# Score matmuls of a transformer block with two key tiles at once, one in each half of the array's rows

**Trace summary.** How to read it: one execution, slowest core, us unless ns; L and a number is a source line. 1 busy time by engine, 2 the same in 40 slices (tenths; PEclk the granted TensorE clock), 3 DMA queues, 4 the chain that set the end, 5 groups by cost and what they waited for, 6 DMA issues and landing times.

```text
span 918.7 us, 13962 instructions; the slowest of 8 cores (911.2 to 918.7 us)
## 1 busy us (share of the span) xinstructions
PE 841.5 (92%) x4328; PEld 409.7 (45%) x4328; DVE 433.7 (47%) x643; ACT 630.9 (69%) x792; POOL 195.2 (21%) x207
## 2 busy tenths in 40 slices
PE   4899999987779999999999999989798989999997
PEld 1334444542434545455454554544344434444442
DVE  3347475465456464754647546454344341143222
ACT  2765757541358788888888888889774626767664
POOL 0214051332121222312223122221214130030200
PEclk9999999998889999999999999999899999999999
DMA  8994004210111100311001110020260000021022
GB/s 260 279 333 188 1 10 54 61 34 0 12 46 47 47 1 1 60 46 47 1 1 58 47 47 1 1 70 1 92 229 1 1 23 1 1 92 58 36 92 92
DMA packets 17206, 56.76 MB, mean 62 GB/s; under 512 B 2032, under 2 KB 3312, under 8 KB 16624
## 3 DMA queue, kind: packets, MB, share of 16 engines
q1 hardware_dynamic: 17136, 55.88, 19.7%
HBM read 42.24 MB, written 13.63 MB: 61 GB/s over the span
## 4 chain that ended last, share of the span: by engine, by line
PE 76%; DVE 9%; issue 6%; ACT 4%; DMA 4%; POOL 0%; DVEq 0%; SPq 0%; ACTq 0%; POOLq 0%
PE ps L883 12%; PE ps L901 12%; PE ps L789 10%; PE ps L834 9%; PE ps L851 6%; PE ps L911 5%; PE ps L775 5%; PE ps L776 5%; DVE QZ L1239 3%; DMA stg<-u 3%; PE ps L802 2%; PE ps L745 2%; PE ps L756 2%; PE ps L737 2%; PE ps L860 2%
## 5 line engine op out<-in xcount | busy, mean ns | idle before, releaser
L1034 ACT ACTIVATE pt<-ps,small 128x1024 bf16<-128x1024 f32 x320 | 323.5, 1025 | 92.0 <-PE ps L883 85.5
L973 ACT ACTIVATE hb<-ps,cols 128x512 bf16<-128x512 f32 x256 | 172.8, 687 | 83.9 <-PE ps L776 82.9
L883 PE MATMUL ps<-QZ,KM 128*128 128x512 bf16 (+1 forms) x640 | 180.2, 364 | 5.2 <-ACT pt L1034 5.0
L901 PE MATMUL ps<-pt,V 128*128 128x512 bf16 (+3 forms) x640 | 172.6, 352 | 7.7 <-DVE attn L1297 6.7
L1410 POOL TENSOR_TENSOR pt<-pt,cb 128x256 bf16<-128x256 bf16 x128 | 85.7, 674 | 390.7 <-ACT pt L1034 388.7
L834 PE MATMUL ps<-yb,wqk 128*128 128x512 bf16 x512 | 149.2, 388 | 6.4 <-DVE small L1273 3.6
L901 PEld LDWEIGHTS ps<-pt,V 128*128 128x128 bf16 x640 | 62.4, 99 | 77.4 <-issue 16.3
L883 PEld LDWEIGHTS ps<-QZ,KM 128*128 128x128 bf16 x640 | 61.7, 100 | 66.1 <-issue 18.8
L789 PE MATMUL ps<-hb,u2b 128*128 128x512 bf16 x256 | 75.4, 379 | 2.5 <-ACT hb L973 2.2
L789 PE MATMUL ps<-hb,u2c 128*128 128x512 bf16 x256 | 75.4, 379 | 2.0 <-ACT hb L973 1.6
L834 PEld LDWEIGHTS ps<-yb,wqk 128*128 128x128 bf16 x512 | 49.4, 99 | 56.1 <-issue 13.8
(11 more groups left out here) (102 smaller groups left out, 859.4 us busy)
## 6 DMA issues: line engine op xcount, KB each, us to landing
x<-x SPq DMA_DIRECT2D x16, 512.0 KB, 13.0
out<-x SPq DMA_DIRECT2D x32, 256.0 KB, 2.1
stg<-u SPq DMA_DIRECT2D x10, 512.0 KB, 12.0
stg<-v SPq DMA_DIRECT2D x10, 512.0 KB, 11.6
wst<-wq SPq DMA_DIRECT2D x8, 512.0 KB, 4.5
wst<-wk SPq DMA_DIRECT2D x8, 512.0 KB, 5.3
wst<-wv SPq DMA_DIRECT2D x8, 512.0 KB, 7.5
wos<-wo SPq DMA_DIRECT2D x8, 512.0 KB, 5.3
```

What stands on the lines that cost most here:

```text
L883: mm = e.matmul(ps[:, 2 * sl + j, lo:TC], KM[s][:, 128 * kt:128 * (kt + 1)], QZ[s][:, h, TC * c + lo:TC * (c + 1)], start=True, stop=True)
L901: mm = e.matmul(ps[:, b, lo:TC], V[gr % 2][:, kt, pr, 64 * h:64 * h + 128], pt[:, i % 4, j, lo:TC], start=(kt == 0), stop=(kt == 4 * c + 3 ...
L973: e.activation(HB[F][:, g % 4, :], ps[:, g % 3, :], AF.Gelu_apprx_tanh, bias=cols[:, C_B1 + fc:C_B1 + fc + 1]).then_inc(*gelu.made(F, g))
L1034: e.activation(pt[:, i % 4, :, lo:TC], ps[:, 2 * sl:2 * sl + 2, lo:TC], AF.Exp, bias=nbias[:, col:col + 1], scale=0.125).then_inc(*expo.ma ...
```

**Starting point.**

| what | value |
| --- | --- |
| time, median of 3 runs | 950.17 us (920.73 to 1041.84) |
| the profiled execution, its own time | 920.36 us |
| its span (slowest core; all cores) | 918.7 us (911.2 to 918.7) |
| granted TensorE clock, mean of a core | 0.985 to 0.991 |
| TensorE busy | 92% of the span |
| ScalarE busy | 69% |
| VectorE busy | 47% |
| GpSimd busy | 21% |
| DMA | 62 GB/s in the mean |

**Reference program.**

```python
def ffn(x):      # U1 1024x256, V1 256x4096, U2 4096x256, V2 256x1024
    return gelu(x @ U1 @ V1 + b1) @ U2 @ V2 + b2
def attn(x):     # 16 heads of 64, 2048 positions
    q, k, v = x @ Q_w + Q_b, x @ K_w + K_b, x @ V_w + V_b
    logits = einsum('bqhd,bkhd->bhqk', q, k) / sqrt(64)
    scores = softmax(where(causal, -1e5, logits))
    return einsum('bhqk,bkhd->bqhd', scores, v) @ O_w + O_b
x = x + 0.5 * ffn(layernorm(x))
x = x + attn(layernorm(x))
x = x + 0.5 * ffn(layernorm(x))
```

**Change tried.** The zero-padded queries go. QN holds the queries of both heads as the projection gives them, on all 128 partitions; QX holds the same with the two heads' partitions exchanged, copied by two DMAs for each chunk of 512. Of the keys the even tiles are written to KE, the odd ones to a small buffer KO, and from there two DMAs for each chunk write them to KX with the heads exchanged. The first matmul of a step takes the head's own 64 partitions of KE and QN, the second takes the other 64 partitions of KX and QX, so that the two stand in the two halves of the array's rows and contract over 64 each. The two results go to two PSUM banks as before. VectorE writes the queries with one instruction in place of two and the keys with two in place of one; GpSimd's zero fills are gone. A step waits in addition for the exchanged copies.

```diff
@@ -78,7 +78,6 @@
     put(1, 9, ("keep",))
     put(1, 20, ("ones", 0))
     put(2, 18, ("ones", 1))
-    put(2, 20, ("zeros", 1))
     put(3, 1, ("firstw",), ("loadqk", 0, 0), ("loadqk", 0, 1), ("loadvb", 0), ("loadcf",))
     for c in range(1, NCH):
         for m in range(NM):
@@ -167,7 +166,6 @@
 
 
     yield "handover",
-    yield "zeros", 0
     yield from q_group(bk, 0, 0)
     for m in range(NM):
         yield "v2", 1, 3, m, (5, 3, 4, 0, 1, 2)[m % 6]
@@ -471,7 +469,7 @@
     R_X, R_YB, R_AT = region(64 * KB), region(32 * KB), region(32 * KB)
     R_V, R_QK, R_PT, R_W = region(24 * KB), region(24 * KB), region(8 * KB), region(16 * KB)
     R_SQ, R_RS, R_VAR = region(8 * KB), region(4 * KB), region(4 * KB)
-    R_C = region(5 * KB)
+    R_C, R_KO = region(5 * KB), region(512)
 
     x = at("x", [NCH, NM, TC], F32, R_X)
     yb = at("yb", [NCH, NM, TC], BF16, R_YB)
@@ -499,8 +497,13 @@
     qm1 = at("qm", [2, 2, TC], BF16, R_QK + 8 * KB)
 
     V = [at(f"V{i}", [16, 2, 192], BF16, R_V + 12 * KB * i) for i in range(2)]
-    QZ = [at(f"QZ{i}", [2, S], BF16, R_QK + 12 * KB * i) for i in range(2)]
-    KM = [at(f"KM{i}", [S], BF16, R_QK + 12 * KB * i + 8 * KB) for i in range(2)]
+
+
+    QN = [at(f"QN{i}", [S], BF16, R_QK + 12 * KB * i) for i in range(2)]
+    QX = [at(f"QX{i}", [S], BF16, R_QK + 12 * KB * i + 4 * KB) for i in range(2)]
+    KE = [at(f"KE{i}", [S // 256, 128], BF16, R_QK + 12 * KB * i + 8 * KB) for i in range(2)]
+    KX = [at(f"KX{i}", [S // 256, 128], BF16, R_QK + 12 * KB * i + 10 * KB) for i in range(2)]
+    KO = [at("KO0", [2, 128], BF16, R_C + 2 * KB + 384), at("KO1", [2, 128], BF16, R_KO)]
     pt = at("pt", [4, 2, TC], BF16, R_PT)
     wqk = at("wqk", [2, NM, 128], BF16, R_W)
     wvb = at("wvb", [NM, 256], BF16, R_W + 4 * KB)
@@ -531,6 +534,8 @@
     l_x = [[signal(f"landed_x{c}{i}", 16) for i in range(4)] for c in range(NCH)]
     l_st = [signal(f"landed_stage{i}", 16) for i in range(NST)]
     l_w = [signal(f"landed_w{i}", 16) for i in range(2)]
+    l_qx = [signal(f"exchanged_q{i}", 16) for i in range(2)]
+    l_kx = [signal(f"exchanged_k{i}", 16) for i in range(2)]
     l_wo = [signal(f"landed_wo{i}", 16) for i in range(3)]
     l_keep = [signal(f"kept{i}", 16) for i in range(4)]
     l_out = signal("landed_out", 16)
@@ -650,6 +655,23 @@
         def loadcf():
             e.dma_start(sel[:, :, :], d_cf).then_inc(*l_cf.made())
 
+        def q(p, ch, k, b):
+            if k < NM - 1:
+                return
+            s, csl = sc(p), slice(TC * ch, TC * (ch + 1))
+            w.wait_ge(*emptied.at("q", p, ch))
+            for h in range(2):
+                e.dma_start(QX[s][64 - 64 * h:128 - 64 * h, csl], QN[s][64 * h:64 * h + 64, csl]
+                            ).then_inc(*l_qx[s].made(p, ch, h))
+
+        def k(p, ch, k, b, by):
+            if k < NM - 1:
+                return
+            w.wait_ge(*free("k", p, ch))
+            for h in range(2):
+                e.dma_start(KX[sc(p)][64 - 64 * h:128 - 64 * h, 2 * ch:2 * ch + 2, :],
+                            KO[ch % 2][64 * h:64 * h + 64, :, :]).then_inc(*l_kx[ch % 2].made(p, ch, h))
+
         def loado(m):
             if m < 3:
                 w.wait_ge(*av.at(LAST[5]))
@@ -675,7 +697,7 @@
                 w.wait_ge(*emptied.at("v2", F, c, m))
                 e.dma_start(d_out[c, :, m, :], x[:, c, m, :]).then_inc(*l_out.made(c, m))
 
-        parts = dict(begin=begin, loadw=loadw, loadx=loadx, loadv2=loadv2, keep=keep, firstw=firstw,
+        parts = dict(q=q, k=k, begin=begin, loadw=loadw, loadx=loadx, loadv2=loadv2, keep=keep, firstw=firstw,
                      loadqk=loadqk, loadwv=loadwv, loadvb=loadvb, loadcf=loadcf, loado=loado,
                      reload=reload, turn=turn, v2=v2)
         for what, *tile in order():
@@ -878,11 +900,15 @@
                 w.wait_ge(*expo.at(i - 2))
             w.wait_ge(*emptied.at("q", p, 3))
             w.wait_ge(*free("k", p, 3))
-            for j in range(2):
-                kt = 2 * r + j
-                mm = e.matmul(ps[:, 2 * sl + j, lo:TC], KM[s][:, 128 * kt:128 * (kt + 1)],
-                              QZ[s][:, h, TC * c + lo:TC * (c + 1)], start=True, stop=True)
-            mm.then_inc(*score.made(i))
+            w.wait_ge(*l_qx[s].at(p, 3, 1))
+            for ch in (2, 3):
+                w.wait_ge(*l_kx[ch % 2].at(p, ch, 1))
+
+            q = slice(TC * c + lo, TC * (c + 1))
+            own, other = slice(64 * h, 64 * h + 64), slice(64 - 64 * h, 128 - 64 * h)
+            e.matmul(ps[:, 2 * sl, lo:TC], KE[s][own, r, :], QN[s][own, q], start=True, stop=True)
+            e.matmul(ps[:, 2 * sl + 1, lo:TC], KX[s][other, r, :], QX[s][other, q], start=True, stop=True
+                     ).then_inc(*score.made(i))
 
         def do_av(i):
             p, c, h, r, n, it = STEPS[i]
@@ -1009,9 +1035,13 @@
             if k < NM - 1 or by != "ACT":
                 return
             w.wait_ge(*product.at("k", p, ch))
-            w.wait_ge(*filled.at("zeros", 1, 1))
             w.wait_ge(*l_cols.at())
-            e.activation(KM[sc(p)][:, TC * ch:TC * (ch + 1)], ps[:, b, :], AF.Identity,
+            if ch >= 2:
+                w.wait_ge(*l_kx[ch % 2].at(p, ch - 2, 1))
+            halves = ps[:, b, :].rearrange("p (t a f) -> p t a f", a=2, f=128)
+            e.activation(KE[sc(p)][:, 2 * ch:2 * ch + 2, :], halves[:, :, 0, :], AF.Identity,
+                         bias=cols[:, C_KB + p:C_KB + p + 1])
+            e.activation(KO[ch % 2][:, :, :], halves[:, :, 1, :], AF.Identity,
                          bias=cols[:, C_KB + p:C_KB + p + 1]).then_inc(*emptied_s.made("k", p, ch))
 
         def bound(p):
@@ -1208,9 +1238,9 @@
 
         def qk_free(p):
 
-            if p < 2:
-                w.wait_ge(*filled.at("zeros", sc(p), 1))
-            else:
+            if p == 1:
+                w.wait_ge(*down.at(1, NCH * NF - 1))
+            elif p > 1:
                 w.wait_ge(*score.at(LAST[p - 2]))
 
         def square(p, j, ch, pieces):
@@ -1224,8 +1254,8 @@
                 w.wait_ge(*product.at("norm", p, j - 1, ch))
             else:
                 w.wait_ge(*product.at("norm", p - 1, 1, ch))
-            for r, src in pieces:
-                mul = e.tensor_tensor((nsq_a if p else nsq_b)[r, n % 4, :], src, src, OP.mult)
+            for o, src in pieces:
+                mul = e.tensor_tensor((nsq_a if p else nsq_b)[:, n % 4, o], src, src, OP.mult)
             mul.then_inc(*squared.made("qk", p, j, ch))
 
         def q(p, ch, k, b):
@@ -1234,24 +1264,30 @@
             s, csl = sc(p), slice(TC * ch, TC * (ch + 1))
             w.wait_ge(*product.at("q", p, ch))
             qk_free(p)
-            for h in range(2):
-                r = slice(64 * h, 64 * h + 64)
-                out = e.tensor_scalar(QZ[s][r, h, csl], ps[r, b, :], cols[r, C_QB + p:C_QB + p + 1], None, OP.add)
-            out.then_inc(*emptied.made("q", p, ch))
+            e.tensor_scalar(QN[s][:, csl], ps[:, b, :], cols[:, C_QB + p:C_QB + p + 1], None, OP.add
+                            ).then_inc(*emptied.made("q", p, ch))
             w.wait_ge(*emptied.at("q", p, ch))
-            square(p, 0, ch, [(slice(64 * h, 64 * h + 64), QZ[s][64 * h:64 * h + 64, h, csl]) for h in range(2)])
+            square(p, 0, ch, [(slice(0, TC), QN[s][:, csl])])
 
         def k(p, ch, k, b, by):
             if k < NM - 1:
                 return
-            s, csl = sc(p), slice(TC * ch, TC * (ch + 1))
+            s = sc(p)
             if by == "DVE":
                 w.wait_ge(*product.at("k", p, ch))
                 qk_free(p)
-                e.tensor_scalar(KM[s][:, csl], ps[:, b, :], cols[:, C_KB + p:C_KB + p + 1], None, OP.add
-                                ).then_inc(*emptied.made("k", p, ch))
+                if ch >= 2:
+                    w.wait_ge(*l_kx[ch % 2].at(p, ch - 2, 1))
+                else:
+                    w.wait_ge(*l_kx[ch % 2].at(p - 1, ch + 2, 1))
+                halves = ps[:, b, :].rearrange("p (t a f) -> p t a f", a=2, f=128)
+                e.tensor_scalar(KE[s][:, 2 * ch:2 * ch + 2, :], halves[:, :, 0, :],
+                                cols[:, C_KB + p:C_KB + p + 1], None, OP.add)
+                e.tensor_scalar(KO[ch % 2][:, :, :], halves[:, :, 1, :],
+                                cols[:, C_KB + p:C_KB + p + 1], None, OP.add).then_inc(*emptied.made("k", p, ch))
             w.wait_ge(*free("k", p, ch))
-            square(p, 1, ch, [(slice(0, 128), KM[s][:, csl])])
+            square(p, 1, ch, [(slice(0, 256), KE[s][:, 2 * ch:2 * ch + 2, :].rearrange("p t f -> p (t f)")),
+                              (slice(256, TC), KO[ch % 2][:, :, :].rearrange("p t f -> p (t f)"))])
 
         def v(gr, kt0, n, b):
             if n < 7:
@@ -1373,21 +1409,6 @@
             w.wait_ge(*weight_p.at("u2", 7))
             e.memset(V[i][:, :, :, 64:128], 1.0).then_inc(*filled.made("ones", i))
 
-        def zeros(i):
-            if i == 0:
```

(15 more changed lines are left out.)

**Forecast.** Attention was taken to run at TensorE's pace, with ScalarE close behind. Gains of 35, 6 and 5 less 2 make 44 us; less 13 for changes of shape, 920 - 31 = 889 us, range 862 to 970.

**After the run.** Change in run time: -0.8%.

The changed kernel takes 915.48 us (median of 6 runs, 913.84 to 1002.69); the kernel before, timed in the same way, 923.99 us (median of 6 runs, 920.73 to 1041.84). The ratio is 0.992, with a 95% interval of 0.9895 to 0.9947: about 7 us faster, where 31 us were forecast. The ratio leaves out runs in which the cores of one die had a lower clock; medians and highest times include them. The profiled execution took 916.6 us, with a span of 914.2 us.

A forecast was written before the change was run, and what follows sets the result against it.

The forecast's parts named there:

- The overlap: Score matmuls of the 320 attention steps: run in both array halves, they save 62 us if changing shape is free.
- The pace of a step: Attention, 244 to 741 us: TensorE sets the pace, a full step being seven matmuls of 0.215 us, 1.51 us.
- The price of a change of shape: Between half and full array in attention steps: 640 changes at an estimated 0.02 us take 13 us.
- The way to slower: Rival, attention steps: the array runs empty at each change, 640 x 0.166 = 106 us lost, about 960 us; chance 0.35.
- ScalarE's ceiling: Attention's first seven pairs: ScalarE, 87% busy, could reach about 95%, limiting the gain to 35 us; last pair gives 6.
- the second eviction and the zero fills: Passage from the FFN: sparing VectorE's second query eviction and the zero fills saves about 5 us.
- The exchange: DMA copies of queries and keys: small, mostly ahead of their use, costing 2 us at the first scores.

**Why the prediction was right in direction and wrong in size.**

**The outcome and its cause.** The change made the kernel 0.8% faster (ratio 0.992, 0.9895 to 0.9947), 915.48 us. The overlap of the two score matmuls works and gives nothing in sum, because TensorE pays 0.10 us at each change between matmuls on all 128 rows (full array) and on 64 rows (half array), twice in each of 320 steps. With the same buffers and copies, but both score matmuls on the full array one behind the other, the kernel took 912.36 us (ratio 0.990): no slower than with the halves. (Its logits mix the two heads, so it is a measure of time and no kernel to use.) The 0.8% that is left comes from VectorE, which evicts and squares the queries in one instruction in place of two. With these two instructions put back the kernel took 926.08 us (ratio 1.005), 12 us more; the rest of the change costs about 5 us. TensorE's idle time on core 1 goes the same way: 75.6 us before, 63.5 after, 74.0 with the two instructions put back.

That the forecast had the direction right is luck in part. It gave 0.47 to a gain of over 2%, 0.34 to a loss of over 2% and the least, 0.19, to what came, a change within 2%. It expected the gain from the overlap, which gave none in sum, and the gain that came is in a term that it put at 5 us of 44.

**The pace of a step: right.** The prediction took a matmul of 512 columns at 0.215 us of the queue and a full step (two score matmuls, two with the values, three projections) at seven of them, and said that TensorE sets the pace. The trace after shows a full step of 1.50 us, next to 1.51 before, and ScalarE at 88%.

**The overlap: right.** The prediction said 62 us if the halves overlap and nothing is paid for them. Both matmuls of a pair start within 0.01 us of each other, and where the pairs of two steps stood one behind the other, the second followed the first at 0.22 us. With the second one moved into the same half as the first, so that they cannot overlap, the kernel took 963.71 us (ratio 1.046), 49 us more than with the overlap.

**The price of a change of shape: wrong by a factor of five, and this is the term that failed.** The prediction took "640 such changes at an estimated 0.02 us", 13 us. No row stood behind the 0.02. Measured: the three projections ahead of a pair take 0.74 us, not 0.65, and the next full-array matmul follows the pair at 0.32, not 0.215, about 0.10 us each. With one full-array matmul put between the two score matmuls, four changes in a step in place of two, the kernel took 1029.73 us, 66 us above the 963.71 of the kernel with two changes and no overlap: 0.103 us each. At 0.10 us the 640 changes are 64 us, and cancel the 62. In the total 51 us of them are seen (963.71 us, ratio 1.0458, against 912.36, ratio 0.9899, for the same serial matmuls without changes). Most of the other 13 fall where TensorE waited anyway: its idle time on core 1 is 52.2 us with the changes and 905.5 - 842.0 = 63.5 us without. A full step wins next to nothing (0.215 against 0.20), and a step on the causal diagonal, of 256 columns, whose overlap is worth only 0.108 us, loses about 0.09. With 64 us for the changes, 62 for the overlap, 12 for VectorE and 2 for the exchange the prediction's own sum would have been 920 - 8 = 912 us.

**The way to slower: right as a mechanism, too dear.** The prediction gave 0.35 to a kernel that ends slower. It priced a change at 0.166 us, the time shown for one matmul less the distance to the next, as if the array ran empty each time, and came to 960 us. The Trainium skill, TensorEngine Tiling (Array Packing), Key Properties, says that a change of mode drains the engine and gives no price. The traces agree with a stop at each change and put it at 0.10 us. What they show beside it is that the weight load, 93 ns, is not done ahead at a change from full to half array: it starts 0.01 us before its matmul, where on the full array it starts 0.21 us before. A load of 93 ns that nothing covers is about the whole price, 0.10 us; whether the stop is the load or the emptying of the array was not told apart.

**ScalarE's ceiling: not reached.** Of the overlap's 62 us, 54 fall in the first seven pairs of heads, and the prediction cut them to 35, since ScalarE was 87% busy. No step got short enough: a full step stays 1.50 us.

**VectorE: undersized, and in the wrong place.** The prediction gave 5 us to the second eviction and the zero fills, in the passage from the FFN. The second eviction and the second squaring alone are worth 12 us (926.08 us with them, ratio 1.0054 against 0.9921), and a good part lies inside attention: between 243 and 640 us the matmul that sums the squares waited 11.1 us before, 1.2 after, 8.8 with the two instructions back. The zero fills were not tried alone.

**The exchange: right.** The prediction said small, 2 us. Without any copy and its wait, the kernel with full-array scores took 909.46 us (ratio 0.9881, 0.9865 to 0.9896) against 912.36 (0.988 to 0.9918): small, and not clear of the noise.

**The clock: not in the sum.** TensorE's granted clock, as the mean of a core over the span, was 0.973 to 0.983 with the halves and 0.979 to 0.989 with full-array scores, and most of the difference lies where attention's last pair of heads begins, an estimated 4 us. The rows are in the last section.

**What to carry to other kernels.**

By the distances measured here, halving a matmul in the array's rows pays by the length of the run of half-array matmuls, not by their count: each run costs two changes, here 0.2 us together, and one pair of 512 columns gives back 0.215, one of 256 columns 0.108. Where half-array and full-array work alternate, group the half-array work until several pairs follow each other, or leave the zeros in. The grouping was tried only in the last pair of heads, 30 changes fewer, and its gain is not shown by the times. And when a change touches several engines, try it with the main idea taken out: here the side effect on VectorE was the whole gain. No kernel with correct logits was tried that has this side effect without the halves.

**What was not expected of the hardware.**

At a change between full and half array the queue of weight loads stands still for 0.23 to 0.42 us, and the load starts with its matmul (at 450.65 us, the matmul at 450.66), while on the full array it runs 0.21 us ahead (at 450.34 us, the matmul at 450.55). Within a run of half-array matmuls there is no such stop: two in the same half follow each other at 0.22 us, like full ones.

Where the last pair of heads begins, TensorE waits in short gaps and its granted clock falls, and it falls for longer with the halves. A window of the kernel before, of the kernel after and of the kernel with both scores on the full array (us, busy of PE, PEld, DVE, ACT, POOL, clock, DMA share, GB/s):

```profile
640.00:740.00 100.00, 90.14 (x422) 41.38 (x420) 41.51 (x59) 63.92 (x74) 24.87 (x24) 0.97 0.22 74
```

```profile
640.00:740.00 100.00, 90.41 (x403) 32.48 (x402) 40.58 (x59) 57.85 (x68) 25.91 (x25) 0.91 0.22 75
```

```profile
640.00:740.00 100.00, 88.29 (x414) 39.82 (x411) 41.88 (x61) 59.38 (x71) 26.28 (x25) 0.97 0.24 80
```

Such a mean is made of stretches at two levels, 1.00 (2.4 GHz) and 0.50 (1.2 GHz). In the kernel after TensorE is busy for 2.15 of the 4.50 us from 640.0 to 644.5, and from 645 to 651 us the clock is 0.50:

```profile
640.00:644.50 4.50, 2.15 (x10) 0.50 (x9) 3.12 (x9) 3.12 (x6) 0.00 (x0) 1.00 0.06 15
645.00:651.00 6.00, 6.00 (x20) 1.67 (x20) 2.65 (x5) 3.94 (x5) 1.78 (x3) 0.50 0.50 159
```

It is not chance of one core. Over the eight cores this window has a clock of 0.91 to 0.95 in the kernel after and 0.95 to 0.99 with full-array scores, which differs from it in nothing but the use of the halves; before the change it is 0.97 to 0.98. With the halves and VectorE's two instructions back it is 0.91 to 0.93. Over the whole span the clock of a core is 0.973 to 0.983 in every execution of the kernel after that the ratio counts, and 0.979 to 0.989 with full-array scores. So the lower clock goes with the halves, though between 335 and 640 us both kernels have 0.99 to 1.00; 0.93 in place of 0.97, the means over the cores, is an estimated 4 us in 100. From the matmul of the last pair's softmax bound (at 644.84 and 645.34 us) to the end of the span the two kernels take 269.4 and 265.0 us, which fits. Why the halves bring the lower clock was not isolated.
